# Weights of the first two heads through the x queue, rounded on GpSimd, with a new order of tiles in the first LayerNorm stage

## The diff under test

The six weights of the first two heads now come as f32 over SyncE's queue, between the tiles of x, into four staging buffers: two that were x buffers and two that take the first sums of absolute weights afterwards. GpSimd then rounds each into its bf16 buffer with a `tensor_copy`. The x ring has four buffers instead of six, and a tile is one transfer instead of two halves. On TensorE V runs one tile behind the transposes, and tiles 4 to 13 have one projection of K or Q each. V has two PSUM banks of its own, K and Q have two others. The loops of VectorE and ScalarE follow that order.

```diff
--- before.py
+++ after.py
@@ -100,6 +100,7 @@
     vw = 129
     NGR = EC // 2
     LASTG, LASTQ = 3, 12
+    STAGED = (0, 1, 3, 4, 6, 7)
     xs = nc.dram_tensor("xs", [T, D], F32, kind="ExternalInput").ap()
     WqL = nc.dram_tensor("WqL", [DC, 128, D], F32, kind="ExternalInput").ap()
@@ -160,9 +161,11 @@
     wk = [at(arena_x_h, f"wk{i}", (128, D), BF16, delta=8 * D + 2 * i * D) for i in (0, 1)]
     xn2 = [at(arena_x_h, f"xn2_{i}", (128, D), BF16, delta=8 * D + 2 * i * D) for i in (0, 1)]
     x1t = [at(arena_bc_h, f"x1t{i}", (128, D), F32, delta=4 * (i + 1) * D) for i in range(3)] + \
-          [at(arena_d_h, "x1t3", (128, D), F32, delta=2 * kw + 2 * vb)] + xt
+          [at(arena_d_h, "x1t3", (128, D), F32, delta=2 * kw + 2 * vb)]
     NX = len(x1t)
     abt = xt + abx
+
+    wst = abx + xt
     arena_n_h = nc.alloc_sbuf_tensor("arena_n", [128, 2 * D], BF16)
@@ -259,6 +262,8 @@
     l1_ev = [S("l1_ev0"), S("l1_ev1")]
     ab_x = [S(f"ab_x{i}") for i in range(4)]
     ab_f = [S(f"ab_f{i}") for i in range(4)]
+    ws_in = [S(f"ws_in{i}") for i in range(4)]
+    wc = S("wc")
     wq_in, wk_in, wv_in = [[S(f"w{n}_in{i}") for i in (0, 1)] for n in "qkv"]
     va = S("va")
     pj, ev, v1s = S("pj"), S("ev"), S("v1s")
@@ -324,6 +329,9 @@
     unit["t", H - 1] = len(unit)
     keys = list(unit)
+    proj1 = [None] * 4 + [(kind_, h_, b_) for b_ in (0, 1) for kind_ in "kq" for h_ in (0, 1)] + \
+            [("k", 0, 2), ("k", 1, 2), None, None]
+
     def by_act(key):
         return key[0] == "v" and key[1] < 2
@@ -333,12 +341,20 @@
     for key in keys:
         copied[key] = (va, ev)[not by_act(key)], sum(by_act(k) == by_act(key) for k in keys[:unit[key] + 1])
+    def bank_nr(n):
+
+        if n >= U0:
+            return 6 + n % 2
+        kind, h = keys[n][:2]
+        return h if kind == "v" else 2 + h
+
     def bank_of(n):
-        return bank[n % 4] if n < U0 else bank[6 + n % 2]
+        return bank[bank_nr(n)]
     def bank_before(n):
-        return keys[n - 4] if 4 <= n < U0 else keys[n - 2] if n >= U0 + 2 else None
+        same = [m for m in range(n) if bank_nr(m) == bank_nr(n)]
+        return keys[same[-1]] if same else None
     NAB = 2 * EC
@@ -399,13 +415,17 @@
             for i in range(TT):
                 if i >= NX:
                     sy.wait_ge(l1_xn, i - NX + 1)
-                sy.dma_start(out=x1t[i % NX][:, 0:hD], in_=xs[i * 128:(i + 1) * 128, 0:hD]).then_inc(l1_x[i % NX], 16)
-                sy.dma_start(out=x1t[i % NX][:, hD:D], in_=xs[i * 128:(i + 1) * 128, hD:D]).then_inc(l1_x[i % NX], 16)
+                sy.dma_start(out=x1t[i % NX], in_=xs[i * 128:(i + 1) * 128, :]).then_inc(l1_x[i % NX], 16)
+                for k in range(6):
+                    if STAGED[k] == i:
+                        if k >= 4:
+                            sy.wait_ge(wc, k - 3)
+                        sy.dma_start(out=wst[k % 4], in_=(WvR, WkL, WqL)[k // 2][k % 2]).then_inc(ws_in[k % 4], 16)
             for i in range(NAB):
                 wi, ec, _ = abs_of(i)
-                if i < 2:
-
-                    sy.wait_ge(l1_xn, 11 + i)
+                if i < 4:
+
+                    sy.wait_ge(wc, 3 + i)
                 elif i >= 4:
                     sy.wait_ge(ab_f[i % 4], i // 4)
                 sy.dma_start(out=abt[i % 4], in_=(UpL, GateL)[wi][ec]).then_inc(ab_x[i % 4], 16)
@@ -461,15 +481,9 @@
         @blk.gpsimd
         def _(g):
             g.dma_start(out=identb_b[:, :], in_=identb_in[:, :]).then_inc(i_in, 16)
-            g.wait_ge(l1_mv, 1)
-            for h in (0, 1):
-                g.dma_start(out=wv[h], in_=WvR[h]).then_inc(wv_in[h], 16)
-            g.wait_ge(l1_mv, 3)
-            for h in (0, 1):
-                g.dma_start(out=wk[h], in_=WkL[h]).then_inc(wk_in[h], 16)
-            g.wait_ge(l1_mv, 6)
-            for h in (0, 1):
-                g.dma_start(out=wq[h], in_=WqL[h]).then_inc(wq_in[h], 16)
+            for k in range(6):
+                g.wait_ge(ws_in[k % 4], 16 * (k // 4 + 1))
+                g.tensor_copy((wv, wk, wq)[k // 2][k % 2], wst[k % 4]).then_inc(wc, 1)
             g.dma_start(out=masks_b[:, :], in_=masks_in[:, :]).then_inc(c_in, 16)
             g.dma_start(out=G_b, in_=G_in[:, :]).then_inc(c_in, 16)
             g.dma_start(out=U_b[:, :], in_=U_in[:, :]).then_inc(c_in, 16)
@@ -565,7 +579,7 @@
             def st1(i):
-                v.wait_ge(l1_x[i % NX], 32 * (i // NX + 1))
+                v.wait_ge(l1_x[i % NX], 16 * (i // NX + 1))
                 if i >= 1:
                     v.wait_ge(l1_mv, i)
                 for c in range(4):
@@ -629,30 +643,16 @@
             st1(0)
             nm1(0)
             st1(1)
-            for i in range(4):
-                nm1(i + 1)
+            for i in range(TT):
                 ev1(i)
-                st1(i + 2)
-            for b in (0, 1):
-                for j in range(4):
-                    nm1(4 * b + j + 5)
-                    if j < 2:
-                        copy_k(j, b)
-                    else:
-                        copy_q(j - 2, b)
-                    ev1(4 * b + j + 4)
-                    st1(4 * b + j + 6)
-            nm1(13)
-            st1(14)
-            nm1(14)
-            copy_k(0, 2)
-            ev1(12)
-            ev1(13)
-            st1(15)
-            nm1(15)
-            copy_k(1, 2)
-            ev1(14)
-            ev1(15)
+                if i + 1 < TT:
+                    nm1(i + 1)
+                if i + 2 < TT:
+                    st1(i + 2)
+                if proj1[i] and proj1[i][0] == "k":
+                    copy_k(*proj1[i][1:])
+                elif proj1[i] and proj1[i][0] == "q":
+                    copy_q(*proj1[i][1:])
             v.wait_ge(l1_xn, TT)
             for i in range(3):
@@ -955,27 +955,15 @@
             rs1(0)
             xn(0)
             rs1(1)
-            for i in range(4):
-                xn(i + 1)
+            for i in range(TT):
                 ev1(i)
-                rs1(i + 2)
-            xn(5)
-            rs1(6)
-            for b in (0, 1):
-                for h in (0, 1):
-                    copy_v(h, b)
-                for j in range(4):
-                    xn(4 * b + j + 6)
-                    ev1(4 * b + j + 4)
-                    rs1(4 * b + j + 7)
-            for h in (0, 1):
-                copy_v(h, 2)
-            xn(14)
-            ev1(12)
-            rs1(15)
-            xn(15)
-            for i in (13, 14, 15):
-                ev1(i)
+                if i + 1 < TT:
+                    xn(i + 1)
+                if i + 2 < TT:
+                    rs1(i + 2)
+                if i >= 4 and i % 4 == 0:
+                    for h in (0, 1):
+                        copy_v(h, i // 4 - 1)
             absum((1,))
             for h in (0, 1):
                 copy_v(h, 3)
@@ -1117,8 +1105,10 @@
                 n = unit[kind, h, tb]
                 if dcs[0] == 0:
                     free(n)
-                    if tb == 0:
-                        t.wait_ge((wq_in, wk_in)[kind == "k"][h % 2], 16 * (h // 2 + 1))
+                    if tb == 0 and h < 2:
+                        t.wait_ge(wc, 5 + h - 2 * (kind == "k"))
+                    elif tb == 0:
+                        t.wait_ge((wq_in, wk_in)[kind == "k"][h % 2], 16 * (h // 2))
                 w = (wq, wk)[kind == "k"][h % 2]
                 for dc in dcs:
                     ins = t.matmul(bank_of(n), w[:, dc * 128:(dc + 1) * 128], h_Tv[:, dc, tb * 512:(tb + 1) * 512],
@@ -1131,8 +1121,10 @@
                 n = unit["v", h, c // 4]
                 if c % 4 == 0:
                     free(n)
-                    if c == 0:
-                        t.wait_ge(wv_in[h % 2], 16 * (h // 2 + 1))
+                    if c == 0 and h < 2:
+                        t.wait_ge(wc, 1 + h)
+                    elif c == 0:
+                        t.wait_ge(wv_in[h % 2], 16 * (h // 2))
                 for dc in range(DC):
                     ins = t.matmul(bank_of(n)[:, (c % 4) * 128:(c % 4 + 1) * 128], h_Tv[:, dc, c * 128:(c + 1) * 128],
                                    wv[h % 2][:, dc * 128:(dc + 1) * 128],
@@ -1167,21 +1159,15 @@
                 for h in (0, 1):
                     proj_v(h, i)
-            for i in range(4):
+            for i in range(TT):
                 tr1(i)
-                tiles_v(i)
-            for b in (0, 1):
-                for j in range(4):
-                    proj("kkqq"[j], j % 2, b, range(DC))
-                    tr1(4 * b + j + 4)
-                for j in range(4):
-                    tiles_v(4 * b + j + 4)
-            for h in (0, 1):
-                proj("k", h, 2, range(DC))
-                tr1(12 + 2 * h)
-                tr1(13 + 2 * h)
-            for j in range(4):
-                tiles_v(12 + j)
+                if i >= 1 and i % 4 == 0:
+                    tiles_v(i - 1)
+                if proj1[i]:
+                    proj(*proj1[i], range(DC))
```

(3 more changed lines are left out.)

## What the kernel has to compute

```python
# x: (4, 2048, 2048) f32; 16 heads of 128; W_up, W_gate: (8192, 2048); W_down: (2048, 8192)
def attn(x):                      # q, k, v = x @ Wq, x @ Wk, x @ Wv, split into heads
    scores = einsum('bthd,bshd->bhts', q, k) * tril(ones)   # masked scores are 0, not -inf
    p = softmax(scores / T ** 0.5)
    return einsum('bhts,bshd->bthd', p, v).reshape(B, T, D) @ Wo
def ffn(x):                       # ternary weights: clip(round(W / s), -1, 1) * s, s = mean|W|
    return (silu(x @ tern(W_up).T) * (x @ tern(W_gate).T)) @ tern(W_down).T
x = x + layernorm(attn(layernorm(x)))
x = x + layernorm(ffn(layernorm(x)))
```

## Where the time went without the edit

| What | Value |
| --- | --- |
| Time, median of 3 runs | 2316.23 us (2314.02 to 2316.39) |
| Profiled execution, slowest core (core 7) | 2317.1 us span |
| TensorE (PE) busy over the span | 2217.4 us (96%) |
| PE busy from 0 to 145.40 us, granted clock | 99.77 us, 0.95 of full |
| PE busy from 145.40 to 760 us (614.60 us), granted clock | 604.83 us, 1.00 of full |
| PE waits in the first 190 us: for xn; for the copies into h_T; for wv | 18.1; 14.4; 11.5 us |
| PE waits after 145 us that name a DMA | none listed |
| Normalization of one tile on ScalarE (L934) | 2.09 us |
| Copy of half a tile: ScalarE (L939), VectorE (L589) | 1.01, 0.68 us |
| VectorE's four statistics instructions of a tile (L572) | 2.39 to 2.48 us |

### Profiler output for the unedited kernel

The page is one execution under the profiler, slowest core; times in us unless marked ns, Lnnn a source line. Parts: engine busy times, 40 slices in busy tenths (PEclk is TensorE's granted clock), DMA queues, the critical chain, the costliest instruction groups (busy, mean ns, idle before and its releaser), DMA issues.

```text
span 2317.1 us, 39467 instructions; the slowest of 8 cores (2308.1 to 2317.1 us)
## 1 busy us (share of the span) xinstructions
PE 2217.4 (96%) x14744; PEld 1192.9 (51%) x14744; DVE 1042.4 (45%) x1501; ACT 1312.5 (57%) x1524; POOL 154.5 (7%) x296
## 2 busy tenths in 40 slices
PE   4899999999999989799999999999999999999996
PEld 3576667666776644444444444444444444444443
DVE  4545554554545435744444444544443222232335
ACT  3544443444444433576667766677766665666684
POOL 0000000000000000000000000000000000000020
PEclk9999999999999999999999999999999999999998
DMA  9779888878889683888888788787885454656587
GB/s 236 194 182 264 237 220 237 238 228 234 239 232 243 165 173 91 237 228 246 245 232 248 228 244 243 240 243 226 244 245 157 137 146 140 168 139 165 151 229 253
DMA packets 105147, 489.24 MB, mean 211 GB/s; under 512 B 11720, under 2 KB 11736, under 8 KB 79360
## 3 DMA queue, kind: packets, MB, share of 16 engines
q1 hardware_dynamic: 63360, 331.38, 49.1%
q0 software_dynamic: 41600, 155.34, 26.7%
HBM read 503.45 MB, written 16.78 MB: 225 GB/s over the span
## 4 chain that ended last, share of the span: by engine, by line
PE 88%; DVE 4%; DMA 3%; ACT 2%; issue 2%; DVEq 0%; ACTq 0%; SPq 0%; POOL 0%; POOLq 0%
PE R L1333 38%; PE R L1343 17%; PE R L1124 13%; PE R L1137 10%; PE R L1214 3%; PE R L1249 3%; PE R L1201 3%; DVE stats L572 1%; DMA fs<-DownR 1%; DMA wv<-WvR 1%; PE R L1149 1%; DVE bst L809 1%; DMA fs<-UpL 1%; PE R L1221 0%; DVE x L803 0%
## 5 line engine op out<-in xcount | busy, mean ns | idle before, releaser
L1333 PE MATMUL R<-h_T,tt 128*128 128x512 bf16 x4032 | 870.7, 379 | 1.4 <-DVE tt L765 1.4
L1333 PEld LDWEIGHTS R<-h_T,tt 128*128 128x128 bf16 x4032 | 394.3, 98 | 476.7 <-issue 1.6
L993 ACT ACTIVATE strip<-R 128x512 bf16<-128x512 f32 (+3 forms) x384 | 183.0, 489 | 390.6 <-DVE R L671 272.9
L1137 PE MATMUL R<-wv,arena_a 128*128 128x128 bf16 x4096 | 262.6, 222 | 29.6 <-ACT arena_a L939 14.4
L1137 PEld LDWEIGHTS R<-wv,arena_a 128*128 128x128 bf16 x4096 | 247.2, 100 | 42.6 <-issue 32.4
L1124 PE MATMUL R<-arena_a,wk 128*128 128x512 bf16 x1024 | 248.7, 381 | 3.8 <-DVE Kb L609 2.4
L1012 ACT ACTIVATE tt<-fs,s_up 128x1024 bf16<-128x1024 f32 x126 | 143.7, 1140 | 136.3 <-PE R L1333 136.3
L765 DVE TENSOR_TENSOR tt<-tt,G_b 128x1024 bf16<-128x1024 bf16 x126 | 87.2, 692 | 182.5 <-ACT G_b L1015 182.5
L1012 ACT ACTIVATE tt<-fs,s_gate 128x1024 bf16<-128x1024 f32 x126 | 142.8, 1133 | 15.2 <-DMA fs<-GateL 14.7
L1124 PEld LDWEIGHTS R<-arena_a,wk 128*128 128x128 bf16 x1024 | 97.8, 98 | 101.1 <-issue 7.9
L765 DVE TENSOR_TENSOR tt<-tt,strip 128x1024 bf16<-128x1024 bf16 x126 | 87.2, 692 | 138.9 <-ACT strip L1015 138.8
(11 more groups left out here) (205 smaller groups left out, 2489.5 us busy)
## 6 DMA issues: line engine op xcount, KB each, us to landing
arena_x<-DownR SPq DMA_DIRECT2D x64, 1024.0 KB, 9.9
fs<-UpL SPq DMA_DIRECT2D x126, 512.0 KB, 6.0
fs<-GateL POOLq DMA_DIRECT2D x126, 512.0 KB, 8.1
arena_x<-UpL SPq DMA_DIRECT2D x32, 1024.0 KB, 7.6
arena_x<-GateL SPq DMA_DIRECT2D x32, 1024.0 KB, 8.5
abx<-UpL SPq DMA_DIRECT2D x32, 1024.0 KB, 8.1
abx<-GateL SPq DMA_DIRECT2D x32, 1024.0 KB, 8.7
fs<-DownR SPq DMA_DIRECT2D x64, 512.0 KB, 5.1
```

The lines of the kernel that those rows point to most:

```text
L993: s.activation(pst[e % 4][:, 0:nt * 128], bank[e % 3][:, 0:nt * 128], AF.Exp).then_inc(sx, 1)
L1137: ins = t.matmul(bank_of(n)[:, (c % 4) * 128:(c % 4 + 1) * 128], h_Tv[:, dc, c * 128:(c + 1) * 128], wv[h % 2][:, dc * 128:(dc + 1) * 128] ...
L1333: ins = t.matmul(reg[:, t0:t1], w_t[:, dc * 128:(dc + 1) * 128], h2_Tv[:, dc, t0:t1], start=(dc == 0 and t0 % 512 == 0), stop=(dc == DC - ...
```

## Timing with the edit

Run time went down by 1.1%.

The kernel takes 2290.30 us (2290.18 to 2290.83, 4 runs) against 2316.31 us before: a ratio of 0.9889 (95% interval 0.9876 to 0.9903), 26 us less. The prediction was 2299 us, 17 us less. Some executions of the kernels, of the one before above all, were disturbed (four of the cores, or all, ran longer at a lower granted clock), and the times and ratios here are of the others.

A forecast was written before the change was run, and what follows sets the result against it. TensorE was taken to bind the kernel except in the first stage, where it waits. Start 41 us, ten steps of 6.3, allowances and tail end the stage at 128 instead of 145.96: 17 us less, 2299 us, range 2290 to 2309.

The forecast's parts named there:

- TensorE waits for one tile at a time: First stage: statistics, normalization, transposes and copies follow each other with nothing else ready; TensorE works 99.77 of 145.40 us.
- the ten steps: Tiles 4 to 13, first stage: transposes 0.91, V 1.95, half a projection pair 3.46; 6.3 us each, 63 us.
- the start: First stage: tile 4 lands at about 35 us; after statistics and normalization TensorE starts on it at 41 us.
- 2 us were added for late weights and tiles: During tiles 4 to 13: weights and tiles come at nearly the steps' pace; 2 us added, step 13 ends at 106.
- the last two tiles: Tiles 14 and 15, end of first stage: no projection, so they cost two rounds, 9 us.
- The rest of the tail: End of first stage: last copies and V 3 us, K 6.91, suffix sums with their copy 2.63.
- The 1 us kept for GpSimd and the clock: First stage: 1 us allowed for GpSimd's rounding, off the path if under 5 us, and a lower granted clock.
- The strongest way to slower: GpSimd rounding over 12 us a weight also slows VectorE's statistics; stage ends near 150, kernel 2320 us; slower overall 0.04.
- nothing behind the stage would eat it: Behind the first stage TensorE waits for no DMA, so the 17 us won there stay: 2299 us.

## Afterwards

### Why the prediction was right in its mechanism and too small in size

- **Main cause, shown.** TensorE's new order of work, with the loops written for it, is what made the kernel faster. With the order alone (weights and x as before) the kernel took 2293.9 us against 2316.3, 22.7 of the 26 us by the ratio; with the new weight path alone 2308.2 us, 7.6 us less. From the first projection to the first score it took 96 us before, 96 with the path alone, 96 with the new sequence of VectorE and ScalarE alone, and 76 to 80 in every kernel with TensorE's new order. Two parts of the change are not needed for that: with V on the same tile the whole change took 2290.3 us, and with the normalization ahead of the copies into `h_T` again 2290.0, both as the change.
- **Left open.** PSUM banks of their own for V, and the places of the copies of K, Q and V, were not tried alone. Nor was the old order with both the path and the new sequence. The new sequence alone gave only 7 us, but there TensorE waited 4.7 us for a late weight of Q, and the last rounds were longer than in the kernel before; without the wait, and without the 3.0 us that the projection behind it lost, its first score would come at 139.05 - 4.7 - 3.0 = 131 us, and with the last rounds of before (28.4 us from the end of the first K projection of the third block to the first score instead of 35.1) at 125, both an estimate, against 120.33 with the whole change. TensorE's order was worth some 16 us on top of the sequence and 18 on top of the path; by this estimate it is worth 5 to 11 on top of both.
- **How it works.** Before, projections and V came in groups of four. Beside a projection TensorE had 3.46 + 0.91 us of work per tile and the round of VectorE and ScalarE took 5.26 us, so these two fell behind. TensorE paid for it in the V block, waiting for ScalarE's copies of the last tiles; then VectorE stood at the copy of a K projection that came behind V. The engines stalled in turn. The waits of the kernel before, 50 to 130 us (us in total, times, longest; L1137 is V, L939 ScalarE's copy into `h_T`, L1124 a projection, L609 the copy of K):

```profile
PE R L1137 <- ACT arena_a L939: 8.2, 4, 3.3
DVE Kb L609 <- PE R L1124: 22.3, 3, 10.5
```

- **What the order does about it.** Now each of ten tiles brings 6.1 us of TensorE work, more than a round. The prediction's words, that TensorE waits for one tile at a time with nothing else ready, fit the first four tiles; from tile 4 on its waits lay in the V blocks. The Trainium skill, page "Perfetto Trace Analysis", section "Optimization Strategy", says that where the most contended engine changes between regimes, interleaving the regimes may help; the 22.7 us of the order agree.
- **Right: the ten steps.** The prediction gave each step from tile 4 to 13 6.3 us, 63 us in all, at TensorE's pace. They took 38.47 to 101.53 us, 63.1 us. That the sum fits so closely is in part luck: the first step took 7.8 us, as its transposes and V ran at a lower clock (1.86 and 2.48 us, later 0.89 and 1.79), and the other nine took 6.14 each.
- **Sized wrongly: the start.** It was put at 41 us, from x at 3.7 us a tile beside the old weight transfers, and 2 us were added for late weights and tiles. In whole tiles and one queue x and the weights moved at 3.0 us per MB, so tile 4 landed at 31.5 us and not at 35. Statistics and normalization behind it took 7 us instead of 6, the steps began at 38.47, and none of the 2 us was needed: 4.5 us too much by the end of step 13.
- **Sized wrongly: the last two tiles.** The prediction charged two rounds without a projection, 9 us. Tile 14 was already normalized when step 13 ended, so its transposes followed at once; only the round from tile 14 to 15 showed, 101.53 to 106.83, 5.3 us. That is 3.7 us too much.
- **The rest of the tail.** Last V and copies, K and the suffix sums were given 12.5 us and took 120.33 - 106.83 = 13.5. The 1 us kept for GpSimd and the clock was not needed. In all 4.5 + 3.7 - 1.0 + 1 = 8.2 us, the miss between 2299 and 2290.3 but for half a microsecond. Nearly all errors went the same way, and 2290.3 lies only 0.3 us inside the stated range.
- **Not seen: the price of the old clock.** The sum was built from matmuls at the full rate and came out without it, but it didn't say that 8.0 of the 25.6 us would come from TensorE's busy time, 99.77 us before and 91.81 after (granted clock 0.95 and 0.99).
- **The strongest way to slower did not occur.** It needed over 12 us for each rounding on GpSimd. The trace after shows 1.90 us, and no wait of TensorE for it.
- **The gain stayed.** The prediction held that nothing behind the stage would eat it, since TensorE waits for no DMA there. The stage ended 25.6 us earlier and the kernel is 26 us shorter.

### What to carry to other kernels

When several in-order engines hand tiles to each other, look whether the busiest one stalls in one phase and its feeders in the next. Then spread its independent work evenly, so that every round holds more of it than the feeders' round trip takes (here 6.1 against 5.3 us); finer touches, such as a lag of one tile or the sequence inside the feeders' rounds, were worth nothing once that held. Look at the feeders' sequence first all the same, as it is the smaller change: with their copies ahead of the next normalization TensorE ran 48 us without a wait in the old order too. Gains measured one at a time need not add up: the weights' path gave 7.6 us alone and 3.4 us on top of the order.

### What the runs showed of the hardware

**The clock followed the order.** TensorE in stretches of 10 us (PE, PEld, DVE, ACT, POOL busy with counts, granted clock, DMA share, GB/s); the kernel before:

```profile
100.00:110.00 10.00, 6.34 (x108) 5.88 (x105) 7.52 (x16) 6.47 (x9) 0.00 (x0) 1.00 1.00 243
110.00:120.00 10.00, 9.30 (x84) 7.00 (x85) 2.73 (x6) 5.15 (x7) 0.00 (x0) 0.83 0.33 118
120.00:130.00 10.00, 7.24 (x69) 5.49 (x68) 6.78 (x14) 6.57 (x7) 0.00 (x0) 0.87 0.01 2
```

The kernel after:

```profile
60.00:70.00 10.00, 9.95 (x106) 6.99 (x106) 6.81 (x13) 6.94 (x9) 0.00 (x0) 1.00 0.45 164
```

With the weights' path alone it was 0.66 from 70 to 80 us; with the order alone it was 1.00 from 50 us on. The Trainium skill, page "TensorE: Matmul & The Clock Gate", section "What's actually happening", says that the array runs at 1.2 GHz by default and that activity lifts it to 2.4. The fall behind the stretch with less work agrees; so do the first transposes of the kernel before, with no matmul ahead of them, which took 1.87 us for 16 where later ones took 0.91, though the profile lists the granted clock there as 1.00.

**Rounding on GpSimd is cheap.** Its timeline in the kernel after, start us and us:

```profile
12.38 1.89 POOL L486 CAST wv<-abx 128x2048 bf16<-128x2048 f32 x1 [10.10 <-DMA abx<-WvR]
44.74 1.90 POOL L486 CAST wq<-abx 128x2048 bf16<-128x2048 f32 x1 [6.94 <-DMA abx<-WqL]
```

1.90 us for 128 x 2048 values, less than half of what the prediction allowed; the statistics that VectorE took beside the second of these, from 43.43 us, needed 2.47 us, as elsewhere.

**What rounding on the way costs x is not shown.** x cost 3.6 us per MB in halves of a tile beside weights that were rounded in transfer, and 3.1 in whole tiles beside the same weights moved as f32 in the same GpSimd queue. Two things differ there. With no weights moving, 65 to 75 us, x's queue in the kernel before (halves) and with the path alone (whole tiles); packets, MB, share of 16 engines:

```profile
q1 hardware_dynamic: 769, 2.79, 95.1%
q1 hardware_dynamic: 270, 2.06, 60.0%
```

That is 3.4 and 2.9 us per MB (halves with the order alone: 3.1 in the same stretch), so there is a gap without any rounding too. What is left for the rounding can't be read from these runs.
